# DeepFM on one core: five embedding columns fetched row by row through SyncE instead of by a GpSimd gather

### What is the reference?

```python
B, N_NUM, N_FIELDS, VOCAB, K = 1024, 13, 26, 12500, 64      # 1024 samples, hidden 1024, 512, 256
lin = bias + x_num @ w_num + lin_cat[fid, x_cat].sum(axis=1)
vc = v_cat[fid, x_cat]                                       # B x 26 x 64
v = concatenate([x_num[:, :, None] * v_num[None], vc], axis=1)
sum_v = v.sum(axis=1)
interactions = 0.5 * (sum_v * sum_v - (v * v).sum(axis=1)).sum(axis=1, keepdims=True)
h = relu(concatenate([x_num, vc.reshape(B, -1)], axis=1) @ W1 + b1)
h = relu(h @ W2 + b2)
h = relu(h @ W3 + b3)
y = lin + interactions + h @ Wo + bo
```

### Which lines change?

Five columns, of (tile, field) (6, 24), (6, 25), (5, 25), (7, 24) and (7, 25), are no longer gathered by GpSimd. SyncE fetches them row by row through the whole run: 640 transfers of 260 bytes, in batches of 16, each with its byte offset in a register that was loaded from SBUF. They land in two small buffers, one of them part of `raw`, and ScalarE copies them into `emb` after part 4 of the tile ("bring home"). In the last tile block 12 is used before blocks 10 and 11. VectorE computes the row offsets at the start. The weight chunks after the first three are issued by ScalarE, three in flight where there were two. The last tiles are written out rather than looped over, and the table's fields are rotated on the way in so that fields 24 and 25 stand first.

```diff
-LAST_BLOCKS = BLOCKS[:GROUPS - 2] + [[k] for k in range(2 * (GROUPS - 2), KB)]
+LAST_BLOCKS = BLOCKS[:GROUPS - 2] + [[KB - 1]] + [[k] for k in BLOCKS[GROUPS - 2]]
...
-IN_FLIGHT = 2
+IN_FLIGHT = 3
...
+ALONE = [(TILES - 2, FIELDS - 2), (TILES - 2, FIELDS - 1), (TILES - 3, FIELDS - 1), (TILES - 1, FIELDS - 2),
+         (TILES - 1, FIELDS - 1)]
+EARLY_ALONE = 2
+ROW_BYTES = 4 * ROW
+ALONE_OF = {t: [c for c, (u, _) in enumerate(ALONE) if u == t] for t in sorted({u for u, _ in ALONE})}
+RUN = 32
...
+GATHERED_FIELDS = FIELDS - len(ALONE_FIELDS)
+BATCH_ROWS = RUN // 2
+BATCHES_TO_VECTORS = 4
+BATCHES_TO_NUMBERS = 10
+BATCHES_BEFORE = {4: 5, 5: 11, 6: 17, 7: 23}
...
+        emb_late = raw[:, at:at + (len(ALONE) - EARLY_ALONE) * ROW]
...
+        def emb_alone(c0, c1):
+            if c1 <= EARLY_ALONE:
+                return emb_early[:, c0 * ROW:c1 * ROW]
+            return emb_late[:, (c0 - EARLY_ALONE) * ROW:(c1 - EARLY_ALONE) * ROW]
...
+            sp.dma_start(rows_alone[:, :], x_cat_alone).then_inc(cat_alone_loaded, 16)
...
+            table_bytes = table.bitcast(U8).rearrange("n e -> (n e)")
+
+            def load_alone(n0, n1):
+
+                c, b = divmod(n0, P)
+                q, i = divmod(b, RUN)
+                found = nc.values_load_multi_w_load_instructions(
+                    rows_alone[q:q + 1, c * RUN + i:c * RUN + i + n1 - n0], engines=[mybir.EngineType.SP], min_val=0,
+                    max_val=(len(ALONE_FIELDS) * VOCAB - 1) * ROW_BYTES,
+                    skip_runtime_bounds_check_because="VectorE clamps the row numbers")[1]
+                for j, at in enumerate(found):
+                    sp.dma_start(emb_alone(c, c + 1)[b + j:b + j + 1, :].bitcast(U8),
+                                 table_bytes[bass.ds(at, ROW_BYTES)].unsqueeze(0)).then_inc(alone_loaded[c], 16)
...
-                load_chunk(j)
+            for j in range(IN_FLIGHT):
+                sp.dma_start(*chunk_source(j)).then_inc(chunk_loaded[chunk_slot(j)], 16)
             load_xnum(1, 1)
-            for j in range(RAW_SLOTS, CHUNKS):
-                load_chunk(j)
+            sp.wait_ge(rows_alone_ready, 1)
+            done = 0
+            while done < BATCHES_TO_VECTORS * BATCH_ROWS:
+                load_alone(done, done + BATCH_ROWS)
+                done += BATCH_ROWS
             sp.dma_start(vectors_all[:, :], vectors.to_broadcast((P, H2 + H3))).then_inc(vectors_loaded, 16)
+            while done < BATCHES_TO_NUMBERS * BATCH_ROWS:
+                load_alone(done, done + BATCH_ROWS)
+                done += BATCH_ROWS
...
-            with sp.Fori(0, (TILES - 2) // 2) as i:
-                for p in range(2):
-                    sp.wait_ge(xnum_ready, 2 * i + p + 1)
-                    load_xnum(2 * i + p + 2, p)
+
+            late = done
+            for t in range(2, TILES):
+                while t in BATCHES_BEFORE and done < late + BATCHES_BEFORE[t] * BATCH_ROWS:
+                    load_alone(done, done + BATCH_ROWS)
+                    done += BATCH_ROWS
+                sp.wait_ge(xnum_ready, t - 1)
+                load_xnum(t, t % 2)
+            while done < len(ALONE) * P:
+                load_alone(done, done + BATCH_ROWS)
+                done += BATCH_ROWS
...
+                gather(t, p, fields, last)
+
+            for t in range(2, min(ALONE_OF)):
+                gather_over(t, t % 2)
+            for t in ALONE_OF:
+                gather_over(t, t % 2, FIELDS - len(ALONE_OF[t]), t == TILES - 1)
...
-                if last and g in (SPLIT_GROUP, SPLIT_GROUP + 1):
-                    pe.wait_ge(gathered_alone[g - SPLIT_GROUP], 2 * GATHERED)
-                elif last and g == LAST_GROUPS - 1:
-                    pe.wait_ge(gathered[p][GROUPS - 1], 2 * GATHERED * use)
+            def turn_x(t, p, g, use, last=False, alone=0):
+
+                if alone and blocks(last)[g][-1] == KB - 1:
+                    pe.wait_ge(alone_home, list(ALONE_OF).index(t) + 1)
+                    if alone == 1:
+                        pe.wait_ge(gathered[p][GROUPS - 1], (2 * use - 1) * GATHERED)
+                elif last and g > SPLIT_GROUP:
+                    pe.wait_ge(gathered_alone[g - SPLIT_GROUP - 1], 2 * GATHERED)
                 else:
...
+                n = j + IN_FLIGHT
+                if n < CHUNKS:
+                    if n >= RAW_SLOTS:
+                        act.wait_ge(w_lo_ready, n - RAW_SLOTS + 1)
+                    act.dma_start(*chunk_source(n)).then_inc(chunk_loaded[chunk_slot(n)], 16)
...
+            def bring_home(t, p):
+
+                cs = ALONE_OF[t]
+                for c in cs:
+                    act.wait_ge(alone_loaded[c], P * 16)
+                act.wait_ge(x_turned, group_no(t - 1, 0))
+                act.wait_ge(sum_done, t - 1)
+                act.wait_ge(sq_done, t - 1)
+                act.activation(emb[p][:, ALONE[cs[0]][1] * ROW:], emb_alone(cs[0], cs[-1] + 1),
+                               ACT.Copy).then_inc(alone_home, 1)
...
-                for g in range(4, len(blocks(last))):
+                x_part(t, p, 4)
+                if alone:
+                    bring_home(t, p)
+                for g in range(5, len(blocks(last))):
                     x_part(t, p, g, last=last)
...
+            def row_numbers_alone():
+
+                dve.wait_ge(cat_alone_loaded, 16)
+                spare = wrap[0:RUNS, 0:len(ALONE) * RUN]
+                dve.tensor_scalar(spare, rows_alone[:, :], 0.0, float(VOCAB), ALU.is_lt,
+                                  ALU.mult).then_inc(alone_step, 1)
+                dve.wait_ge(alone_step, 1)
+                dve.scalar_tensor_tensor(out=rows_alone[:, :], in0=rows_alone[:, :], scalar=float(VOCAB - 1), in1=spare,
+                                         op0=ALU.min, op1=ALU.add).then_inc(alone_step, 1)
+                dve.wait_ge(alone_step, 2)
+                for c, (_, f) in enumerate(ALONE):
+                    own = rows_alone[:, c * RUN:(c + 1) * RUN]
+                    dve.tensor_scalar(own, own, 0.0, float(ALONE_FIELDS.index(f) * VOCAB), ALU.max,
+                                      ALU.add).then_inc(alone_step, 1)
+                dve.wait_ge(alone_step, 2 + len(ALONE))
+                dve.tensor_scalar(rows_alone[:, :], rows_alone[:, :], float(ROW_BYTES), 0.0, ALU.mult,
+                                  ALU.add).then_inc(rows_alone_ready, 1)
...
+    table = np.roll(table, len(ALONE_FIELDS), axis=0).reshape(FIELDS * VOCAB, ROW)
...
+        "x_cat": cat,
+        "x_cat_alone": cat[:, [t * FIELDS + f for t, f in ALONE]].reshape(RUNS, RUN, len(ALONE)).transpose(
+            0, 2, 1).reshape(RUNS, len(ALONE) * RUN),
```

More of the change, by code:

```diff
@@ L8 @@
 I32 = mybir.dt.int32
+U8 = mybir.dt.uint8
 ALU = mybir.AluOpType
@@ L56, with deepfm @@
 GATHERED = 16
-def deepfm(nc, table, x_cat, x_num_rows, x_num, v_num, w_num, W1, W2, W3, vectors, out):
+ALONE = [(TILES - 2, FIELDS - 2), (TILES - 2, FIELDS - 1), (TILES - 3, FIELDS - 1), (TILES - 1, FIELDS - 2),
[4 more added lines that the diff above has]
+RUN = 32
+RUNS = P // RUN
+ALONE_FIELDS = sorted({f for _, f in ALONE})
+GATHERED_FIELDS = FIELDS - len(ALONE_FIELDS)
[3 more added lines that the diff above has]
+BATCHES_BEFORE = {4: 5, 5: 11, 6: 17, 7: 23}
+def deepfm(nc, table, x_cat, x_cat_alone, x_num_rows, x_num, v_num, w_num, W1, W2, W3, vectors, out):
     with ExitStack() as ctx:
@@ L81, in deepfm @@
         wrap = sb("wrap", [P, TILES * FIELDS], I32)
-        first_row = sb("first_row", [P, TILES * FIELDS], I32)
+        first_row = sb("first_row", [P, FIELDS], I32)
+        rows_alone = sb("rows_alone", [RUNS, len(ALONE) * RUN], I32)
+        emb_early = sb("emb_early", [P, EARLY_ALONE * ROW])
         rows = [sb(f"rows{p}", [P, FIELDS], I32) for p in range(2)]
@@ L124, in deepfm @@
         gather_open = sem("gather_open")
+        cat_alone_loaded = sem("cat_alone_loaded")
+        alone_step = sem("alone_step")
+        rows_alone_ready = sem("rows_alone_ready")
+        alone_loaded = [sem(f"alone_loaded{c}") for c in range(len(ALONE))]
+        alone_home = sem("alone_home")
         stored = sem("stored")
@@ L165, in deepfm, with chunk_source @@
         tail_h2_ready = [sem(f"tail_h2_ready{n}") for n in range(2)]
+        def emb_alone(c0, c1):
+            if c1 <= EARLY_ALONE:
+                return emb_early[:, c0 * ROW:c1 * ROW]
+            return emb_late[:, (c0 - EARLY_ALONE) * ROW:(c1 - EARLY_ALONE) * ROW]
+        def chunk_source(j):
+            if j < KB:
+                return chunk_raw(j), W1[j * P:(j + 1) * P, :]
+            if j < KB + W2_CHUNKS:
+                b = (j - KB) * W2_CHUNK
+                return (chunk_raw(j).rearrange("p (b n) -> p b n", n=H2),
+                        W2.rearrange("(b p) n -> p b n", p=P)[:, b:b + W2_CHUNK, :])
+            return chunk_raw(j).rearrange("p (b n) -> p b n", n=H3), W3.rearrange("(b p) n -> p b n", p=P)
         def slot(p, g):
@@ L226, in _ @@
```

(82 more changed lines are left out.)

### Where does the old version spend its time?

How to read it: one execution, slowest core, us unless ns; L and a number is a source line. 1 busy time by engine, 2 the same in 40 slices (tenths; PEclk the granted TensorE clock), 3 DMA queues, 4 the chain that set the end, 5 groups by cost and what they waited for, 6 DMA issues and landing times. The chain is left out here.

```text
span 283.6 us, 3423 instructions
## 1 busy us (share of the span) xinstructions
PE 242.0 (85%) x1168; PEld 190.8 (67%) x1168; DVE 123.6 (44%) x306; ACT 73.3 (26%) x128; POOL 200.0 (71%) x215
## 2 busy tenths in 40 slices
PE   0349888989899879979799879989799979998996
PEld 0237546767788658857687658858588858876785
DVE  1957666538422624125332525126231434325653
ACT  3545554222121213022121313013030402113151
POOL 4777777777777777777777777777777777777400
PEclk9987999999999999999999999999899999999999
DMA  6779888363234333333234332333333332333200
GB/s 214 210 248 254 239 251 233 27 110 29 32 27 28 28 29 34 26 26 28 33 27 27 26 27 34 26 27 27 26 27 27 26 28 26 26 29 27 21 0 3
DMA packets 11881, 18.38 MB, mean 65 GB/s; under 512 B 4096, under 2 KB 5504, under 8 KB 11872
## 3 DMA queue, kind: packets, MB, share of 16 engines
q0 software_dynamic: 6656, 6.94, 29.1%
q1 hardware_dynamic: 5216, 11.33, 12.0%
HBM read 18.25 MB, written 0.00 MB: 64 GB/s over the span
## 5 line engine op out<-in xcount | busy, mean ns | idle before, releaser
L260 POOL DMA_INDIRECT emb<-in_table,rows x208 | 199.0, 957 | 65.7 <-issue 61.6
L310 PE MATMUL acc<-w_hi,x_hi 128*128 128x512 f32 x208 | 88.7, 426 | 0.0
L310 PE MATMUL acc<-w_lo,x_hi 128*128 128x512 f32 x208 | 83.4, 401 | 0.0
L318 PE MATMUL acc<-w_hi,x_lo 128*128 128x512 f32 x208 | 67.2, 403 | 1.7 <-DVE x_lo L694 1.7
L694 DVE TENSOR_TENSOR x_lo<-xT,x_hi 128x256 fp32r<-128x256 f32 (+1 forms) x57 | 22.7, 399 | 93.4 <-ACT x_hi L553 93.4
L553 ACT ACTIVATE x_hi<-xT 128x256 fp32r<-128x256 f32 (+1 forms) x57 | 20.8, 365 | 151.9 <-PE xT L292 151.6
L292 PE MATMUL xT<-ident,emb 128*128 128x128 f32 x104 | 23.0, 296 | 36.6 <-DMA emb<-in_table,rows 36.1
L318 PEld LDWEIGHTS acc<-w_hi,x_lo 128*128 128x128 f32 x208 | 39.5, 192 | 12.4 <-DVE x_lo L694 3.8
L310 PEld LDWEIGHTS acc<-w_hi,x_hi 128*128 128x128 f32 x208 | 40.6, 195 | 8.9 <-ACT x_hi L553 1.6
L292 PEld LDWEIGHTS xT<-ident,emb 128*128 128x128 f32 x104 | 12.6, 145 | 50.2 <-DMA emb<-in_table,rows 36.1
L310 PEld LDWEIGHTS acc<-w_lo,x_hi 128*128 128x128 f32 x208 | 40.5, 195 | 6.2
(11 more groups left out here) (92 smaller groups left out, 176.2 us busy)
## 6 DMA issues: line engine op xcount, KB each, us to landing
raw<-in_W SPq DMA_DIRECT2D x18, 512.0 KB, 4.7
emb<-in_table,rows POOLq DMA_INDIRECT x208, 3.3
emb<-in_w_num SPq DMA_DIRECT2D x1, 504.8 KB, 4.1
raw<-in_v_num SPq DMA_DIRECT2D x1, 416.0 KB, 3.5
xnum<-in_x_num SPq DMA_DIRECT2D x8, 48.0 KB, 2.9
vectors_all<-in_vectors SPq DMA_DIRECT2D x1, 384.0 KB, 6.0
cat<-in_x_cat SPq DMA_DIRECT2D x1, 104.0 KB, 2.0
raw<-in_x_num_rows SPq DMA_DIRECT2D x1, 52.0 KB, 4.7
```

Source lines behind the costliest of these rows:

```text
L260: pool.indirect_dma_start(emb[p][:, f * ROW:(f + 1) * ROW], None, table, bass.IndirectOffsetOnAxis(ap=rows[p][:, f:f + 1], axis=0),).then_ ...
L310: pe.matmul(acc[p][h][:, :], x_hi[slot(p, g)][:, n * P:(n + 1) * P], w[:, k, h * BANK:(h + 1) * BANK], start=False, stop=False)
L318: mm = pe.matmul(acc[p][h][:, :], x_lo[slot(p, g)][:, n * P:(n + 1) * P], w1_hi[:, k, h * BANK:(h + 1) * BANK], start=False, stop=k == KB - 1)
```

### How long did it take before?

| | |
|---|---|
| time, median of 3 | 285.53 us (285.41 to 285.93) |
| the profiled execution: its own time / its span | 285.81 us / 283.6 us |
| mean granted clock of TensorE | 0.982 of full speed |
| TensorE (PE) busy | 242.0 us, 85% |
| VectorE (DVE) busy | 123.6 us, 44% |
| ScalarE (ACT) busy | 73.3 us, 26% |
| GpSimd (POOL) busy | 200.0 us, 71% |
| gathers' queue, share of 16 DMA engines | 29.1%, 6656 packets |
| queue of the other transfers, the same | 12.0%, 5216 packets |

### Faster or slower?

The edit cost 3.6% of the run time.

| | before | after |
|---|---|---|
| time, median of 4 runs each, same chip | 285.66 us (285.41 to 285.93) | 296.11 us (295.05 to 296.93) |
| ratio, 95% interval | | 1.036 (1.034 to 1.038), slower |
| the profiled execution: time / span | 285.81 / 283.6 us | 296.93 / 295.1 us |
| end of layer 1 of the last tile (first turn of `h`) | 271.11 us | 282.71 us |
| tail from there to the end of the span | 12.5 us | 12.4 us |

The account below looks back on a forecast made before the run. GpSimd's gathers were taken to set the end: five fewer save 6.3 us, of which TensorE keeps 2 to 2.5, against layer 1's end at 271.1 with the tail unchanged. Forecast 283.1 us, range 280.6 to 289.0.

Parts of the forecast that it names:

- GpSimd sets the end before: On GpSimd, 208 gathers at 1.25 us each run without real pause; taking five out saves 6.3 us there.
- TensorE can't follow: In tiles 6 and 7, TensorE keeps only 2 to 2.5 us of the 6.3; layer 1 ends near 268.6 to 269.2.
- one term: TensorE from tile 7's first turn to group 4's turn: 20.3 us needed before, perhaps 0.6 us of it waiting.
- At 0.36 us a row the rows are done near 240: On SyncE, 640 row transfers finish near 240, ahead of the last tile's block 12 near 258.
- The chunks issued by ScalarE and the copies hide: Weight chunks lie early, where TensorE has slack; three extra ScalarE copies, under half a us each, hide.
- SyncE had the time: SyncE, idle for most of the run before, has time to issue the 640 row transfers.
- The strongest way to the other side: SyncE rows at 405 ns or more: block 12 near 270, end near 290 us; slower by over 0.2%: chance 0.24.

### Why was the prediction wrong?

The prediction was 283.1 us, faster; the measured time is 296.11 us against 285.66 us. The main cause: SyncE cannot issue 640 rows in time. Each batch of 16 rows needs a load of its offsets, which makes it about 0.40 us a row; the last row is issued at 272.7 us, and TensorE stands still for 10.3 us before block 12 of the last tile. With only the repeated loads of row offsets taken away (the rows fetched are then the wrong ones) the same kernel took 281.43 us against 286.28 us for the kernel before.

- GpSimd sets the end before, and five gathers less are worth 6.3 us on it: right in size. With the repeated offset loads taken away its last gather started at 259.04 us against 265.51 before, 6.5 us earlier. In the changed kernel a gather took 0.95 us as before, but a stall of 3.3 us left only 3.8 us of the gain (261.74 us).
- TensorE can't follow, and only 2 to 2.5 us remain: the mechanism was right, one term gave too small a gain. With the offset loads gone, tile 6's last full group was turned at 232.33 us and tile 7 began at 239.75 us, where 232.5 and 239.8 were forecast. But from there to group 4 TensorE took 18.4 us, where 20.3 less 0.6 us of waiting were counted. The kernel before had stood idle for 1.5 us of that stretch, 1.29 us of it in one wait for a gather; the remaining 0.4 us stay open. So layer 1 ended at 267.04 us, not 268.6 to 269.2, and the gain was 4.85 us.
- "At 0.36 us a row the rows are done near 240": this is the step that failed. The load of 16 offsets, for which the kernel before has no row, was given no term of its own; it took 1.23 us a batch, 0.077 us a row, 49 us over 40 batches. The row itself took 0.33 us, less than the 330 + 46 + 29 ns that the rows of before would give, and 0.36 lay between the two with no row to show it. With some batches slower (the first 64 rows took 26.56 us) and the numeric and other loads between, the last row was issued at 272.7 us instead of 240, where it was wanted at 258 by the forecast and at 264 in the trace.
- The chunks issued by ScalarE and the copies hide: no cost of theirs was seen, as the run with 281.43 us contains them all, but neither was tried alone.
- That SyncE had the time was taken from its idle share. What was not looked at is what else it issues in order: the numeric data went out at 72.8 us instead of 57.1 us behind ten batches of rows, and VectorE waited 7.8 us for it.
- The strongest way to the other side was the right one: rows that come late for block 12. Its rate was right by luck. Its 330 + 46 + 29 = 405 ns a row are near the measured 0.40 us, but that is 0.33 us for the row and 0.08 us for the load of offsets, which it did not count. Its time of 290 us, itself outside the stated range, was short: the last rows came 4 us later than the 270 us put there, and the three blocks behind them took 8.4 us instead of 6, as TensorE ran at half clock for 5 us of it (granted clock 0.50).

The end of layer 1 moved from 267.04 us (offset loads gone) to 282.71 us (the change), 15.7 us in three parts. Group 4 was turned 2.7 us later, after the stall of tile 1 (260.80 - 258.12). From there to the turn of block 12 it took 13.5 us against 3.0, which is 10.5. From there to the end of layer 1 it took 8.4 us against 5.9, which is 2.5 at the lower clock. The first part made no difference in the changed kernel, as the rows landed when they did. With the numeric data issued four batches earlier the stall was gone and group 4 was turned at 258.37 us, yet the kernel took 309.44 us, because SyncE then waited 12.4 us for the weights and every later row was late by about as much.

With four columns, 512 rows that end at 219 us, the kernel took 284.53 us against 286.28: the idea pays where the rows arrive in time. With five columns and block 12 used last in the last tile it took 291.23 us against 286.28, a loss of 4.95 us instead of 10.45, so about half of the loss was the new order of the blocks, which lets the late block hold up two that were ready.

### What carries over to other kernels?

A stream of small transfers has a rate, and it is worth something only while the stream ends before its reader: multiply the pitch, with the loading of the offsets in it, by the number of rows and compare it with the time of use before pricing what it saves elsewhere. An engine that is idle by share still issues in order, so a long stream delays whatever is queued behind it, and a wait in the midst of it delays the whole rest of the stream. Put work on data that may be late last, behind all that is sure to be there.

### What did the runs show of the hardware?

- A one-row transfer of 260 bytes was issued by SyncE in 228 ns, one of 96 partitions in 330 ns (median), so the issue cost was not the same for every shape.
- Loading 16 offsets from SBUF into registers took 1.23 us in one instruction, more than five such issues.
- 640 row transfers beside 203 gathers left the gather as it was: 954 against 957 ns each.
- In the changed kernel three chunks of `W` were in flight, issued by ScalarE, and took 6.5 us each to land (median; 5.4 to 6.0 us in the four other runs with three in flight), against 4.7 us with two in flight before; ScalarE's wait for chunks still fell from 14.9 to 8.5 us.
